# Feed-forward maxima over partitions by two TensorE transposes, VectorE's projection work in shorter pieces, eight groups of sums in the last attention unit

**Profiler page.** The page is one execution under the profiler, slowest core; times in us unless marked ns, Lnnn a source line. Parts: engine busy times, 40 slices in busy tenths (PEclk is TensorE's granted clock), DMA queues, the critical chain, the costliest instruction groups (busy, mean ns, idle before and its releaser), DMA issues. The chain is left out here.

```text
span 2711.3 us, 63954 instructions
## 1 busy us (share of the span) xinstructions
PE 2622.2 (97%) x27040; PEld 1184.3 (44%) x27040; DVE 1855.2 (68%) x3077; ACT 1633.4 (60%) x2593; POOL 1751.6 (65%) x899
## 2 busy tenths in 40 slices
PE   5989789999999999999999999999899999999999
PEld 4444334444445444444444344343244444444444
DVE  6788688888888888888888888888632342334231
ACT  2334308888888888888888888888632133213312
POOL 1666538999989999999999999999722120211110
PEclk9999889999999999999999999999999999999999
DMA  6566420111101111111101111010012111201110
GB/s 230 183 180 193 127 90 28 43 30 36 38 28 44 38 32 34 36 36 38 36 30 38 34 37 40 26 59 12 11 55 63 49 30 47 63 16 57 53 32 16
DMA packets 150650, 153.66 MB, mean 57 GB/s; under 512 B 53550, under 2 KB 115374, under 8 KB 149334
## 3 DMA queue, kind: packets, MB, share of 16 engines
q1 hardware_dynamic: 149496, 148.71, 17.9%
q10 hardware_dynamic: 868, 0.86, 0.1%
HBM read 99.16 MB, written 42.76 MB: 52 GB/s over the span
## 5 line engine op out<-in xcount | busy, mean ns | idle before, releaser
L1306 ACT ACTIVATE probs<-st_ps,sc 128x512 f32<-128x512 f32 x2048 | 1268.8, 687 | 253.8 <-PE st_ps L1496 243.2
L1333 DVE TENSOR_REDUCE block_max<-max_ps 128x1 f32<-128x512 f32 x1984 | 1254.5, 685 | 213.6 <-PE max_ps L1426 205.9
L1223 POOL TENSOR_TENSOR psum<-probs 128x1024 f32<-128x1024 f32 x448 | 1057.4, 2388 | 132.8 <-PE l_ps L1524 129.0
L1728 PE MATMUL y_ps<-w,gh 128*128 128x512 f16 x1536 | 332.8, 379 | 0.0
L1809 ACT ACTIVATE gf<-u_ps,b,sc 128x512 f32<-128x512 f32 x128 | 99.5, 777 | 360.3 <-PE u_ps L1718 324.5
L1235 POOL TENSOR_TENSOR psum<-psum,probs 128x1024 f32<-128x1024 f32 x128 | 300.9, 2390 | 0.0
L1786 DVE SCALAR_TENSOR_TENSOR gh<-gf,sc,gh 128x512 f16<-128x512 f32 x128 | 106.6, 838 | 251.1 <-ACT gh L1828 251.1
L1511 PE MATMUL o_ps<-probs,vst 128*32 128x512 f32 x2064 | 269.5, 594 | 0.0
L1511 PE MATMUL o_ps<-probs,values_or_outputs 128*32 128x512 f32 x2048 | 269.4, 592 | 0.0
L1524 PE MATMUL l_ps<-psum,ones 128*32 128x512 f32 x1808 | 237.4, 594 | 3.2 <-POOL psum L1223 2.9
L1728 PEld LDWEIGHTS y_ps<-w,gh 128*128 128x128 f16 x1536 | 150.3, 98 | 181.2
(11 more groups left out here) (157 smaller groups left out, 2801.0 us busy)
## 6 DMA issues: line engine op xcount, KB each, us to landing
keys_or_tokens<-in_L_cond_ff_w SPq DMA_DIRECT2D x16, 1024.0 KB, 8.8
inv_sum<-inverses SPq DMA_DIRECT2D x132, 64.0 KB, 2.0
v<-vt SPq DMA_DIRECT2D x8, 1024.0 KB, 5.9
keys_or_tokens<-in_x SPq DMA_DIRECT2D x8, 1024.0 KB, 8.1
out<-keys_or_tokens SPq DMA_DIRECT2D x7, 1024.0 KB, 4.2
o_hi<-ohl SPq DMA_DIRECT2D x33, 128.0 KB, 1.9
o_lo<-ohl SPq DMA_DIRECT2D x33, 128.0 KB, 1.9
adaw<-in_L_cond_ada_w SPq DMA_DIRECT2D x2, 2048.0 KB, 12.2
```

The lines of the kernel that those rows point to most:

```text
L1223: pool.tensor_tensor(psum2[:, slot_of(u, j), heads, :], probs[:, k % NSLOT, heads, :], probs[:, (k + 1) % NSLOT, heads, :], ALU.add).then_ ...
L1306: act.activation(probs[:, kt % NSLOT, hd, :], st_ps[:, n % RING, :], ACT.Exp, scale=keep["sc"][:, C_ALPHA:C_ALPHA + 1]).then_inc(probs_rea ...
L1333: dve.reduce_max(block_max[:, par, j // NQ, j % NQ:j % NQ + 1], max_ps[:, slot, :], AX.X).then_inc(max_used, 1)
L1728: mm = pe.matmul(y_ps[:, t % 2, :], gh[:, gp, m, t * P:(t + 1) * P], keep["w2"][:, wp, m, :], start=n == 0 and m == 0, stop=n == 2 and m = ...
```

**Starting point.**

| what | value |
|---|---|
| median of 3 runs | 2713.19 us (2712.5 to 2713.2) |
| profiled execution, its own time | 2713.3 us |
| its span | 2711.3 us |
| TensorE busy | 2622.2 us (97%) |
| VectorE busy | 1855.2 us (68%) |
| GpSimd busy | 1751.6 us (65%) |
| ScalarE busy | 1633.4 us (60%) |

**Reference program.**

```python
h = layer_norm(x, ln1_g, ln1_b) * (1 + scale1) + shift1      # scale, shift = split(cond @ ada_w + ada_b)
q, k, v = (split_heads(h @ w + b) for w, b in ((wq, bq), (wk, bk), (wv, bv)))
q, k = rotary(q), rotary(k)
attn = softmax(where(mask, q @ k.T / sqrt(32), -inf))
x = x + merge_heads(attn @ v) @ wo + bo
h = layer_norm(x, ln2_g, ln2_b) * (1 + scale2) + shift2
out = x + gelu(h @ ff_w1 + ff_b1) @ ff_w2 + ff_b2             # exact gelu
```

**Change tried.** The reduction of the feed-forward maxima over partitions leaves GpSimd: TensorE transposes the column of maxima after tile 3 of chunk 2, VectorE reduces and spreads it, and TensorE transposes it back after tile 4. The work on scales in chunk 2 moves from behind tile 1 to behind tile 5, and the part of it that only later stages use moves behind the chunk's last value tile. VectorE's normalisation of chunk c + 2 is cut in two: its statistics stay behind tile 3, the inverse deviations and the normalising move behind tile 5. In chunks 3 to 5 the two weight splits are done one by one, on ScalarE behind tiles 4 and 5, on VectorE behind value tiles 1 and 2, where chunks 3 and 4 had them at the end and chunk 5 had both behind value tile 1. The early loads of keys and queries are issued in chunk 5, before the store of its values, instead of in chunk 6, after the loads of the rotary tables. In the last attention unit no group holds four key tiles; it has eight groups.

```diff
@@ -106,9 +106,19 @@
 def layer_norm_stats(dve, steps, src, stats, mv, var, tmp, rstd, passed):
+    token_stats(dve, steps, src, stats, passed)
+    inverse_deviations(dve, steps, stats, mv, var, tmp, rstd, passed)
+
+
+def token_stats(dve, steps, src, stats, passed):
+
     for t in range(TT):
         last = dve.bn_stats(stats[:, t, :], src[:, t, :])
     steps.then(last, passed)
+
+
+def inverse_deviations(dve, steps, stats, mv, var, tmp, rstd, passed):
+
     for t in range(TT):
         last = dve.bn_aggr(mv[:, t, :], stats[:, t, :])
     steps.then(last)
...
@@ -615,8 +633,6 @@
                         at = (c + 1) * CH % S
                         sp.wait_ge(table_scaled, START + 2 * (c + 1))
                         load_tables(sp, d, tiles["table"], slice(at, at + CH), table_loaded)
-                    if c == NCH - 2:
-                        load_early()
                     for t in range(NT):
                         out = [rows_of(part, t) for part in d["qk"][t // FT]]
                         if splits(c) and t < 2:
@@ -634,6 +650,8 @@
                             n = c * (NT // 2) + t // 2 + 2
                             sp.wait_ge(piece_max_ready, n - 1)
                             load_piece(sp, n // PIECES, n % PIECES, n % 2)
+                    if c == NCH - 3:
+                        load_early()
                     sp.wait_ge(vt_ready, START + (c + 1) * TT)
                     sp.dma_start(d["v"][bass.ds(c * CH, CH), :].rearrange("(t p) n -> p t n", p=P), vt[:, :, :])\
                       .then_inc(v_stored, 16)
@@ -654,6 +672,8 @@
                 start(pe, started["tensor"])
                 def transposes(c, par, tiles):
+                    if c == FIRST + 2 and tiles[0] == 0:
+                        pe.wait_ge(maxima_read, 1)
                     pe.wait_ge(norm_ready, START + (c + 1) * TT)
                     for f in tiles:
@@ -678,6 +698,18 @@
                     pe.matmul(t_ps[:, j % 2, :], queries[0:ROW_MASK + 1, 0, hd, qt * P:(qt + 1) * P],
                               keys[0:ROW_MASK + 1, hd, kc * CH:(kc + 1) * CH], start=True, stop=True).then_inc(early_scores, 1)
+                def turn_maxima():
+
+                    pe.wait_ge(ff_max_ready, 1)
+                    pe.wait_ge(hf_ready, START + (FIRST + 2) * FT)
+                    pe.transpose(t_ps[0:NM, 0, 0:P], tiles["part_max"][:, M_GAIN:N_MAX], keep["ident"][:, :])\
+                      .then_inc(ff_max_turned, 1)
+
+                def turn_maxima_back():
+
+                    pe.wait_ge(ff_max_rows, 2)
+                    pe.transpose(t_ps[:, 1, 0:NM], most_rows[0:NM, :], keep["ident"][0:NM, 0:NM]).then_inc(ff_max_back, 1)
+
                 def early_guard_rows():
                     pe.wait_ge(early_row_ready, 1)
@@ -707,6 +739,10 @@
                         if t < 2 and exists(c + 1):
                             transposes(c + 1, 1 - par, HALVES[t])
+                        if (c, t) == (FIRST, 3):
+                            turn_maxima()
+                        if (c, t) == (FIRST, 4):
+                            turn_maxima_back()
                     for t in range(TT):
                         if t >= 2:
@@ -735,6 +771,21 @@
                     dve.wait_ge(x_loaded[par], START + (c - par + 2) * 8)
                     normalise_chunk(dve, steps, tiles, par, norm_ready, dve_passed)
+                def chunk_stats(c, par, steps):
+
+                    dve.wait_ge(x_loaded[par], START + (c - par + 2) * 8)
+                    token_stats(dve, steps, xs[par], tiles["stats"], dve_passed)
+
+                def chunk_deviations(steps):
+
+                    inverse_deviations(dve, steps, *(tiles[n] for n in ("stats", "mv", "var", "tmp", "rstd")), dve_passed)
+
+                def chunk_normalised(par):
+
+                    for t in range(TT):
+                        dve.tensor_scalar(xs[par][:, t, :], xs[par][:, t, :], tiles["mv"][:, t, 0:1], tiles["rstd"][:, t:t + 1],
+                                          ALU.subtract, ALU.mult).then_inc(norm_ready, 1)
+
                 def table_products(c, pair, odd):
@@ -786,27 +837,34 @@
                     order = [("tile", t) for t in range(NT)] + [("value", t) for t in range(TT)]
                     if c < NCH - 2:
                         order = order[:6] + order[8:10] + order[6:8] + order[10:]
+                    steps = Steps(dve, dve_step, START + (c + 2) * LN_STEPS)
                     for kind, t in order:
                         early_maxima(c, t if kind == "tile" else NT + t)
                         if kind == "value":
                             values(c, t)
-                            if t == 1 and c == LAST_SPLIT:
+                            if t in SPLIT_LOW_AFTER and splits(c) and c != FIRST:
+                                split_low(c, par, SPLIT_LOW_AFTER.index(t))
+                            if t == TT - 1 and c == FIRST:
                                 for n in range(2):
                                     split_low(c, par, n)
+                            if t == TT - 1 and c == FIRST:
+                                scale_rest()
                             continue
                         pair, odd = divmod(t, 2)
                         table_products(c, pair, odd)
                         if odd and c < FIRST:
                             piece_max(c * (NT // 2) + pair)
-                        if t == 1 and c == FIRST:
+                        if t == 3 and c == FIRST:
+                            maxima_to_rows()
+                        if t == 5 and c == FIRST:
                             scale_weights()
                         if t == 3 and exists(c + 2):
-                            normalise(c + 2, par, Steps(dve, dve_step, START + (c + 2) * LN_STEPS))
+                            chunk_stats(c + 2, par, steps)
+                        if t == 5 and exists(c + 2):
+                            chunk_deviations(steps)
+                            chunk_normalised(par)
                     if c == FIRST - 1:
                         most_of_pieces()
-                    if splits(c) and c != LAST_SPLIT:
-                        for n in range(2):
-                            split_low(c, par, n)
                 def split_low(c, par, n):
@@ -828,18 +886,32 @@
                     dve.tensor_reduce(tiles["part_max"][:, M_FF:M_FF + 2],
                                       pieces_max[:, :].rearrange("p (w n) -> p w n", w=2), AX.X, ALU.max).then_inc(ff_max_ready, 1)
+                def maxima_to_rows():
+
+                    dve.wait_ge(ff_max_turned, 1)
+                    dve.reduce_max(most_row[0:NM, :], t_ps[0:NM, 0, 0:P], AX.X).then_inc(ff_max_rows, 1)
+                    dve.wait_ge(ff_max_rows, 1)
+                    dve.tensor_copy(most_rows[0:NM, :], most_row[0:NM, :].to_broadcast([NM, P])).then_inc(ff_max_rows, 1)
+
                 def scale_weights():
                     steps = Steps(dve, bound_step)
                     bounds = Bounds(dve, steps, tiles)
-                    dve.wait_ge(ff_all_max_ready, 1)
-                    scale, unscale, sc = tiles["scale"], tiles["unscale"], keep["sc"]
+                    dve.wait_ge(ff_max_back, 1)
+                    steps.then(dve.tensor_copy(tiles["all_max"][:, M_GAIN:N_MAX], t_ps[:, 1, 0:NM]))
+                    dve.sem_inc(maxima_read, 1)
                     bounds.of_weights(W_1, M_FF, 2)
                     bounds.of_products(B_G, M_FF, M_B1, 1, 1)
                     bounds.powers(W_1, W_2 + 1, TOP)
                     bounds.powers(B_G, B_G + 1, TOP)
                     dve.sem_inc(ff_scale_ready, 1)
+
+                def scale_rest():
+
+                    steps = Steps(dve, bound_step, SCALE_STEPS)
+                    bounds = Bounds(dve, steps, tiles)
+                    scale, unscale, sc = tiles["scale"], tiles["unscale"], keep["sc"]
                     bounds.of_norm(B_H2, 1)
                     bounds.powers(B_H2, B_H2 + 1, TOP)
                     scaled_norm_vectors(dve, keep, tiles, 1, B_H2)
@@ -893,14 +965,12 @@
                         high(c, t)
                         if t % FT == FT - 1 and exists(c + 1):
                             scale_table(c + 1, t // FT)
-                        if t == 4 and c == LAST_SPLIT:
+                        if t in SPLIT_HIGH_AFTER and splits(c) and c != FIRST:
+                            split_high(c, par, SPLIT_HIGH_AFTER.index(t))
+                        if t == NT - 1 and c == FIRST:
+                            act.wait_ge(ff_scale_ready, 1)
                             for n in range(2):
                                 split_high(c, par, n)
-                    if splits(c) and c != LAST_SPLIT:
-                        if c == FIRST:
-                            act.wait_ge(ff_scale_ready, 1)
-                        for n in range(2):
-                            split_high(c, par, n)
                 def split_high(c, par, n):
@@ -948,10 +1018,6 @@
```

(58 more changed lines are left out.)

**Effect.** Change in run time: -0.15%.

The changed kernel takes 2708.32 us (median of 19 runs, 2705.72 to 2712.1) against 2712.5 us before (19 runs beside it): a ratio of 0.9985, 95% interval 0.9979 to 0.9992. It is 4.2 us faster, where 19 us were forecast, and lies above the forecast range. The profiled execution took 2707.57 us, with a span of 2705.5 us.

The account below looks back on a forecast made before the run. TensorE, busy 97% of the span, was taken to bound the kernel. Gains of 3 us (chunk 2), 11 us (early loads with chunk 5) and 5 us (last unit) sum to 19 us: 2694 us forecast, range 2684 to 2704 us.

Parts of the forecast that it names:

- TensorE is the bound, so only its idle time can be won: Whole kernel: TensorE is busy 97% of the span, so the change pays only at four places where it stands still.
- 3 us out of chunk 2's wait of 8.7 us: Chunk 2's value tile: GpSimd's work comes earlier without the reduction, scales still stand before that tile; 3 us won.
- 11 us from the early loads and chunk 5: End of projection: loads issued at about 290 or 291 us, landing about 11 us earlier, chunk 5's gain included.
- its 5 us: Chunk 5: one split, not two, remains before tiles 6 and 7, with no wait for ScalarE; about 5 us earlier.
- The way to a loss, 18 us from slowed scale steps and from splits ahead of tiles 6 and 7 in chunks 3 and 4: Projection: these add about 18 us of waits, early loads land no sooner; 2726 us; chance of slower 0.02.
- The last unit, 5 us: Last attention unit: four adds become two, the 4.26 us wait nearly goes, slow matmuls after it included; 5 us won.

**Why the prediction was wrong.**

**The main cause.** The change made the kernel 4.2 us faster, where 19 us were forecast, and its part in the last attention unit has all of that: the kernel before with only the eight groups there was 5.7 us faster, with intervals that overlap. The projection gave nothing, because VectorE's normalisation of tokens and its splits of the feed-forward weights now stand ahead of tiles that TensorE waits for. This shows in the stage of the projection, the time from a fixed row of matmuls in chunk 0 to the first score block of the attention, in one profile of each kernel:

- with the eight groups alone it took 251.9 us;
- with the maxima turned on TensorE and the scales moved as well, 250.0 us (the times, with their intervals, do not prove this step);
- with the early loads of keys and queries moved as well, 245.9 us, and this kernel took 2703.01 us;
- with the normalisation and the splits moved as well, which is the whole change, 251.1 us and 2708.32 us.

**TensorE is the bound, so only its idle time can be won: right.** The large gains and losses in the two timelines are its waits and the slow matmuls behind them.

**3 us out of chunk 2's wait of 8.7 us: won there and lost in the next chunk.** Chunk 2 became 6.1 us shorter. GpSimd no longer stands idle for 10.18 us behind its reduction, so its work ended at about 168 us, and from there VectorE's small steps, about 1.1 us each before, ran at 0.16 us. But chunk 3 became 7.1 us longer. The term stopped at the end of chunk 2; the scale work that was moved behind chunk 2's last value, and the moved normalisation, stand ahead of chunk 3's tiles. With normalisation and splits where they were, chunk 2 was 4.7 us shorter than before the change and chunk 3 still 4.4 us longer.

**11 us from the early loads and chunk 5: the step that failed.** The loads were to be issued at about 290 or 291 us and to land 11 us earlier. They were issued at 300.88 us, 0.08 us earlier than before, and the first score block that needs them came 0.5 us earlier. Their new place in SyncE's queue was read rightly: with this move alone added to the eight groups, they were issued at 297.65 us instead of 300.90 us, the stage became 4.5 us shorter, and the kernel took 2704.02 us. So the move is worth about 4 us where nothing else is late. What failed is the start that the issue was counted from: I took the end of chunk 5 from the trace before and let nothing but the splits of that chunk move it. Chunks 0 and 3 became 4.0 and 7.1 us longer, for which the sum had no term, and chunk 6 started 3.6 us later than before. Nor did chunk 5 give its 5 us. The wait of 4.63 us at its end was gone, but its value tiles now waited 3.63 us instead of 0.86 us, and the chunk was 1.2 us shorter.

**What made chunks 0 and 3 longer.** In chunk 0 VectorE used to work on the normalisation while TensorE was still making tiles 4 and 5. Behind tile 5, the normalisation stands directly ahead of the first value tile (v_ps in the rows), after a maximum that waits 1.60 us for its piece of the weights; TensorE's wait rose from 1.00 to 2.78 us, and the next 24 matmuls took 7.04 instead of 5.35 us. In chunk 3 the moved scale work holds VectorE first, for 3.1 us; these are its first and its last row after the change:

```profile
188.36 1.12 DVE L201 SCALAR_TENSOR_TENSOR bound<-all_max 128x1 f32<-128x1 f32 x1
...
191.31 0.15 DVE L920 COPY sc<-scale 128x1 f32<-128x1 f32 x1
```

Later in the chunk five small steps of the deviations ran at about 1.1 us beside GpSimd, three before the change. TensorE's wait is 4.50 us, and the 24 matmuls behind it take 7.88 us. With the normalisation alone put back, the value waits of chunks 0 and 3 fell to 0.99 and 1.72 us. With the splits put back too, chunk 3's wait was 2.82 us; no kernel had the scale work alone put back, so its share is argued from the 3.1 us and not shown.

**Why one repair alone did little.** With the normalisation whole again, the splits showed up as three waits of 2.36 to 2.37 us, one split each, and the stage took 250.9 us. With the splits put back alone, the late values stayed, and it took 250.7 us. While the values were late, the waits at the tiles behind a split came to 0.2 us in all, so the late values covered the splits. With both put back the early loads were issued at 294.21 us and the stage took 245.9 us.

**The way to a loss, 18 us from slowed scale steps and from splits ahead of tiles 6 and 7 in chunks 3 and 4: real, but smaller, and by more ways than I named.** No row gave the 18 us; chunks 0 and 3 lost 11.1 us together. The splits also reach TensorE through SyncE's queue. The second split of a chunk runs beside GpSimd's rotation of tiles 6 and 7 and holds it up, so that the last keys are stored later. GpSimd's timeline after the change:

```profile
279.17 2.50 POOL L1003 TENSOR_TENSOR turned<-turned 128x512 f32<-128x512 f32 x2 [1.54 <-DVE turned L800]
...
293.13 4.63 POOL L1003 TENSOR_TENSOR turned<-turned 128x512 f32<-128x512 f32 x2 [6.83 <-DVE turned L800]
```

Two rotations take 2.50 us, but 4.63 us beside the split at 294.29 us. Behind the last key stores of chunk 5 stand the early loads, and behind those of chunk 4 the tokens for which VectorE waited 3.82 us in chunk 5; with the splits alone put back it waited 0.48 us.

**The last unit, 5 us: right.** Two adds of 4.71 us replaced four of 9.38 us, TensorE's wait of 4.26 us became waits of 0.71 and 0.97 us, and this part alone brought 5.7 us (95% interval of the ratio 0.9971 to 0.9989).

**What to carry to other kernels.**

Before counting a wait as won, look at what the moved work stands ahead of next: here chunk 2 won 6.1 us and chunk 3 lost 7.1 us. When work moves to a later place on a busy helper engine, list what now stands ahead of each tile that the main engine waits for, in every iteration, not only in the one that the move was meant for. Count the gain of an earlier load from the last store that stays ahead of it in its queue, and ask what can make that store late. And take delays in one engine's order away together before judging any of them: two repairs that shortened the projection by 0.2 and 0.4 us alone shortened it by 5.2 us as a pair.

**What the runs showed of the hardware.**

VectorE's smallest steps wait for GpSimd's adds. In the last unit, after the change, on VectorE:

```profile
1927.92 0.17 DVE L127 TENSOR_SCALAR tmpC<-varC 128x4 int32<-128x4 int32 x1
1928.13 2.30 DVE L128 TENSOR_SCALAR rstdC<-tmpC 128x4 int32<-128x4 int32 x1
1930.47 2.29 DVE L131 SCALAR_TENSOR_TENSOR tmpC<-rstdC 128x4 f32<-128x4 f32 x1
1932.79 0.16 DVE L133 TENSOR_TENSOR tmpC<-tmpC,varC 128x4 f32<-128x4 f32 x1
```

A step on four elements of each partition takes 0.16 or 0.17 us while GpSimd stands still and 2.3 us beside its adds, which take 2.35 us each (4.71 us for two from 1928.03 us on). In the other direction, a GpSimd add pays for a long VectorE instruction: two rotations of tiles 6 and 7 took 4.63 us beside a weight split, 2.13 us more than the 2.50 us that two took elsewhere, near the 2.33 us of the split. The Trainium skill, "SBUF — State Buffer", section "Who interferes with whom", says that a VectorE instruction with two SBUF inputs contends with a GpSimd instruction that reads SBUF, and that the one that comes second blocks until the first has finished. The rows with two inputs agree, the step at 1930.47 us and the split: the delay is about the length of the other engine's instruction, whichever engine came first. The step at 1928.13 us has one input and took as long, 2.30 us.

In all eight profiles the first early score came 17.0 to 18.2 us after the first early load was issued, whether a value store and four table loads were issued ahead of these loads or behind them (17.7 us before the change, 17.6 us with the loads moved alone). The time from issue to score stayed within 1.2 us, so it is the time of issue that moved the score.
